# Query and key stacks stored and loaded by token halves, with the heads' values ordered value first

## The chip, the cores and the metric

The kernel runs on one core of one Trainium2 chip. Its five engines work side by side: TensorE (PE in the profile, its weight loads as PEld), VectorE (DVE), ScalarE (ACT), GpSimd (POOL) and SyncE (SP), which here issues every DMA. The metric is the device time of one launch over all 16 sequences, in microseconds; lower is better. The kernel before takes 3604.78 us (median of 3 runs, 3600.71 to 3610.52).

## The reference

The input `x` is 16 sequences of 512 tokens with 256 channels, in float32. One layer is computed per sequence:

```
x = x + attn(layernorm(x));  x = x + ffn(layernorm(x))
attn: q, k, v = x Wq.T, x Wk.T, x Wv.T        16 heads of 16 values
      q, k = layernorm over each head's 16 values, * gain + offset
      softmax(q k.T, causal) v, then Wo.T + bo
ffn:  a second causal attention (keys and values from a small latent, with rope),
      then 8 gated experts with the best 2 mixed by a router, plus one shared expert
```

The change touches the queries and keys of the first attention: after the gain (`gq`, `gk`) comes the offset (`bq`, `bk`), and then the scores `q k.T`.

## The kernel before

Everything of one sequence (a batch, `b`) stays on the core; the weights are loaded once. A program order is written out by hand for each engine, and semaphores tie the engines together. Batch `b` runs through a first attention (`a == 0`), a second one (`a == 1`) and the experts. While the experts of batch `b` run, the queries and keys of batch `b + 1` are prepared between them, so that its attention can start at once.

This preparation goes as follows, for four tiles `t` of 128 tokens. TensorE projects the tile (L669), ScalarE copies it to `qn`, and VectorE scales it by the root of the variance (L1262), multiplies by the gain (L1225) and adds the offset (L1226). TensorE turns the tile, so that the 256 query and 256 key columns lie in four groups of 128 partitions (L691). The turned tile is then split into three bfloat16 parts whose sum is the float32 value: ScalarE writes the high part (L1002), VectorE takes the rest (L1268), ScalarE writes the middle part (L1006), VectorE the low one (L1273).

Scores need products of several pairs of these parts. To get them in one matmul, a stack is built: six slots of 16 values, one part of the query in each slot and one part of the key in the same slot of the other operand, 96 partitions in all (`qkt`). Moving rows from 128 partitions of (head, value) to 16 partitions of value with 16 heads beside each other is done by DMA through a buffer in DRAM, `stash`. SyncE does that for each half of the tokens (tiles 0 and 1, then 2 and 3), in `stack_rows` (L466): it stores the high and the middle part (L457), loads three query and three key slots of the high part (L464), stores the low part, loads four slots of the middle part and two of the low one, each load behind a wait for the store that it reads. A store is 128 partitions by 4 groups by 256 tokens, a load 16 partitions by 16 heads by 256 tokens. With both, one contiguous run is 256 tokens of 2 bytes, that is 512 bytes.

TensorE starts on the scores of the next batch behind the last expert. Unit `u` is one tile `j` of query tokens for four heads; `score` (L694) waits for the first half of the stack before unit 0 and for the second half before unit 2, since unit 2 is the first to read tokens 256 and up. Each head is one matmul over `n = (j + 1) * 128` key tokens (L704) and one that adds the causal mask (L710). Behind this, VectorE takes the maxima, ScalarE the exponentials (L1018), and TensorE turns the probabilities (L721) and weighs the values (L732).

Of the kernel before, what the change touches and what calls it, by code (L numbers as in the profile page):

```python
# [34 lines left out]
H = 16  # L35
# [5 lines left out]
NM = G // M  # L41
SPLITS = 6
SD = SPLITS * D
R = 32
# [54 lines left out]
def _build(nc, ctx, dram):  # L99
# [41 lines left out]
    gam = new("gam", [P, 2, D], F32)  # L141
    bet = new("bet", [P, 2, D], F32)
    bo = new("bo", [P, C], F32)
# [22 lines left out]
    rank = new("rank", [P, NT, E], F32)  # L166
    chosen = new("chosen", [P, NT, E], F32)
    den = new("den", [P, NT], F32)
# [4 lines left out]
    comb3 = new("comb3", [P, NT, 3, E], BF16)  # L173
    crest = new("crest", [P, NT, E], F32)
    combt = new("combt", [P, L], BF16)
# [106 lines left out]
    low_ready = Signal(sem("low_ready"), NT)  # L282
    high_stored = Signal(sem("high_stored"), 2 * 16)
    mid_stored = Signal(sem("mid_stored"), 2 * 16)
    low_stored = Signal(sem("low_stored"), 2 * 16)
    stack_loaded = [Signal(sem(f"stack_loaded{half}"), 2 * SPLITS * 16) for half in range(2)]
# [86 lines left out]
    def block_copied(b, a, n):  # L373

        if acts(n):
# [17 lines left out]
    LOADS = {"qkv": 3, "const": 8, "oa": 4, "d": 2, "fold": 16, "expert": 15}  # L393

# [6 lines left out]
    def _(sp):  # L401
# [13 lines left out]
        for n, (g_, b_) in enumerate((("gq", "bq"), ("gk", "bk"))):  # L415
            load("const", gam[:, n], dram[g_].rearrange("(o d) -> o d", o=1).to_broadcast([P, D]))
            load("const", bet[:, n], dram[b_].rearrange("(o d) -> o d", o=1).to_broadcast([P, D]))
        sp.wait_ge(woa_zeroed, 1)
# [36 lines left out]
        def store_part(k, half, signal):  # L455
            tokens = slice(half * 2 * P, (half + 1) * 2 * P)
            sp.dma_start(stash[k].rearrange("(c p) l -> p c l", p=P)[:, :, tokens], part[:, k, :, tokens]).then_inc(signal.sem, 16)  # L457

        def load_slots(k, half):
            tokens = slice(half * 2 * P, (half + 1) * 2 * P)  # L460
            for first, slots in ((0, QUERY_SLOTS[k]), (H, KEY_SLOTS[k])):
                rows = stash[k][first * D:(first + H) * D].rearrange("(h d) l -> d h l", d=D)
                for s in slots:
                    sp.dma_start(qkt[s * D:(s + 1) * D, first:first + H, tokens], rows[:, :, tokens]).then_inc(stack_loaded[half].sem, 16)  # L464

        def stack_rows(b, half):  # L466
# [6 lines left out]
            sp.wait_ge(high_stored.sem, high_stored.at(b, 16 * (half + 1)))  # L473
# [3 lines left out]
            sp.wait_ge(mid_stored.sem, mid_stored.at(b, 16 * (half + 1)))  # L477
            load_slots(1, half)
            sp.wait_ge(low_stored.sem, low_stored.at(b, 16 * (half + 1)))
            load_slots(2, half)  # L480
# [133 lines left out]
    def _(pe):  # L614
# [67 lines left out]
        def turn_qk(b, t):  # L682
            pe.wait_ge(qhat_ready.sem, qhat_ready.at(b, t + 1))
            if t == 0:
                pe.wait_ge(sq_ready.sem, sq_ready.at(b, NT))
            elif t == 1:
                pe.wait_ge(v_ready.sem, v_ready.at(b, NT))
            else:
                pe.wait_ge(rest_ready.sem, rest_ready.at(b, t - 1))
            for c in range(4):  # L690
                ins = nc.tensor.transpose(bank[6 + t % 2][:, c * P:(c + 1) * P], qn[:, t, c * P:(c + 1) * P], ident[:, :])  # L691
# [52 lines left out]
        def attend(b, a, last):  # L744
# [3 lines left out]
            for u in range(UNITS):  # L748
# [3 lines left out]
                if u == 0:  # L752
                    if a == 0:
                        pe.wait_ge(down_added.sem, down_added.at(b, 0))
                        pe.wait_ge(rest_ready.sem, rest_ready.at(b, NT))
                        pe.wait_ge(high_stored.sem, high_stored.at(b, 32))
                        pe.wait_ge(mid_stored.sem, mid_stored.at(b, 32))
                        pe.wait_ge(low_stored.sem, low_stored.at(b, 32))
# [201 lines left out]
    def _(act):  # L960
# [37 lines left out]
        def high_part_qk(b, t):  # L998
            act.wait_ge(qkt_psum.sem, qkt_psum.at(b, t + 1))
            if b > 0 and t % 2 == 0:  # L1000
                act.wait_ge(high_stored.sem, high_stored.at(b - 1, 32))
            copy(part[:, 0, :, t * P:(t + 1) * P], bank[6 + t % 2].rearrange("p (c l) -> p c l", c=4)).then_inc(high_ready.sem, 1)  # L1002

        def mid_part_qk(b, t):
            act.wait_ge(rest_ready.sem, rest_ready.at(b, t + 1))
            copy(part[:, 1, :, t * P:(t + 1) * P], rest[:, t % 2]).then_inc(mid_ready.sem, 1)  # L1006

        def exps(b, a, u, part):
# [5 lines left out]
            if a == 0 and u == 1 and part == 0:  # L1014
                act.wait_ge(mid_stored.sem, mid_stored.at(b, 32))
                act.wait_ge(low_stored.sem, low_stored.at(b, 32))
            for q in range(M * part, M * part + M):
# [145 lines left out]
    def _(dve):  # L1163
# [51 lines left out]
        def first_gains(t):  # L1215
# [3 lines left out]
            dve.wait_ge(gained, t + 1)  # L1219
            tt(v, v, bet[:, :, :].unsqueeze(2).to_broadcast([P, 2, H, D]), ALU.add).then_inc(qhat_ready.sem, 1)  # L1220

        def gains(b, t):
            dve.wait_ge(qn_ready.sem, qn_ready.at(b, t + 1))
            v = qn[:, t].rearrange("p (w h d) -> p w h d", w=2, h=H)
            chain.link(tt(v, v, gam[:, :, :].unsqueeze(2).to_broadcast([P, 2, H, D]), ALU.mult))  # L1225
            tt(v, v, bet[:, :, :].unsqueeze(2).to_broadcast([P, 2, H, D]), ALU.add).then_inc(qhat_ready.sem, 1)  # L1226

# [36 lines left out]
        def rest_qk(b, t):  # L1264
            dve.wait_ge(high_ready.sem, high_ready.at(b, t + 1))
            if t >= 2:
                dve.wait_ge(low_ready.sem, low_ready.at(b, t - 1))
            tt(rest[:, t % 2], bank[6 + t % 2].rearrange("p (c l) -> p c l", c=4), part[:, 0, :, t * P:(t + 1) * P],  # L1268
               ALU.subtract).then_inc(rest_ready.sem, 1)

        def low_part_qk(b, t):
            dve.wait_ge(mid_ready.sem, mid_ready.at(b, t + 1))
            tt(part[:, 2, :, t * P:(t + 1) * P], rest[:, t % 2], part[:, 1, :, t * P:(t + 1) * P], ALU.subtract).then_inc(low_ready.sem, 1)  # L1273

# [307 lines left out]
```

## Time and profile before

| | |
|---|---|
| median of 3 runs | 3604.78 us (3600.71 to 3610.52) |
| the profiled execution, own time | 3605.54 us |
| its span | 3603.8 us |
| TensorE busy | 3270.5 us (91%), 29880 matmuls |
| VectorE busy | 2740.6 us (76%) |
| ScalarE busy | 2142.0 us (59%) |
| DMA queue of SyncE | 188608 packets, 99.21 MB, 18.1% of 16 engines' span |
| qkt loads | 384 of 128 KB, median 6.0 us to landing |
| stash stores | 96 of 256 KB, median 5.7 us to landing |

Busy time is a mean over all stages. A batch takes about 221 us, and only some 36 us of it hold the DMA traffic of the stack, so a change to that traffic is to be read from that stretch alone. "us to landing" is from the issue on SyncE until the data has landed, with whatever stood ahead of it in the queue.

### The profile page before, as it was taken

What the parts mean: (1) busy time and instruction counts of PE and PEld (TensorE: products, weight loads), DVE (VectorE), ACT (ScalarE), POOL (GpSimd) and SP (SyncE); (2) the same over time, 40 slices, a digit from 0 to 9 for tenths busy, and PEclk for the clock granted to TensorE, in tenths of its full rate; (3) what the DMA queues carried; (4) which work ended last, traced back from release to release, by engine and by line L of the source; (5) the groups of instructions that cost most, each with busy time, mean ns of one, the idle gap of its engine ahead of it and who ended that gap; (6) DMA issues with size and microseconds to landing.
All of it is one profiled execution on the core that took longest, in us unless ns stands there. A gap on an engine that the chain in (4) does not pass through costs nothing.

```text
span 3603.8 us, 78881 instructions
## 1 busy us (share of the span) xinstructions
PE 3270.5 (91%) x29880; PEld 2562.6 (71%) x29880; DVE 2740.6 (76%) x5880; ACT 2142.0 (59%) x6105; POOL 945.6 (26%) x656
## 2 busy tenths in 40 slices
PE   4998999989899898999989899899998989989898
PEld 3676776767777677776767767677676776867777
DVE  5887878777777777777777787787887878777775
ACT  3765656556565665646665466665665656566563
POOL 3340232312323222232212323023230232312220
PEclk7999999999999999999999999999999999999999
DMA  7003040120402104040040400404013040220400
GB/s 135 7 12 50 7 59 7 27 40 2 60 7 39 27 2 60 7 54 13 1 60 7 59 8 4 57 7 59 8 20 47 2 59 7 34 33 2 59 2 7
DMA packets 188985, 104.24 MB, mean 29 GB/s; under 512 B 16640, under 2 KB 188544, under 8 KB 188608
## 3 DMA queue, kind: packets, MB, share of 16 engines
q1 hardware_dynamic: 188608, 99.21, 18.1%
q8 instruction: 238, 3.90, 0.4%
q14 instruction: 139, 1.14, 0.1%
HBM read 65.62 MB, written 33.55 MB: 28 GB/s over the span
## 4 chain that ended last, share of the span: by engine, by line
PE 60%; ACT 12%; DMA 11%; DVE 10%; issue 4%; SPq 3%; POOL 1%; ACTq 0%; POOLq 0%; DVEq 0%
PE bank L721 15%; PE bank L732 9%; DMA stash<-part 8%; ACT prob L1018 7%; PE scores L708 6%; PE scores L789 4%; PE scores L709 4%; PE scores L838 4%; SPq L464 3%; PE scores L812 3%; DMA qkt<-stash 3%; PE scores L710 3%; PE bank L669 3%; PE scores L704 2%; PE bank L825 1%
## 5 line engine op out<-in xcount | busy, mean ns | idle before, releaser
L1018 ACT ACTIVATE prob<-scores,negmax 128x128 f32<-128x128 f32 (+3 forms) x2048 | 1059.6, 536 | 304.6 <-DVE negmax L1284 296.3
L1284 DVE TENSOR_REDUCE negmax<-scores 128x1 f32<-128x128 f32 (+3 forms) x2048 | 873.9, 483 | 121.8 <-PE scores L710 107.9
L721 PE MATMUL bank<-ident,prob 128*128 128x128 f32 x5120 | 739.2, 282 | 62.3 <-DVE probt L1292 40.5
L1292 DVE COPY probt<-bank 128x512 f32<-128x512 f32 x896 | 596.9, 684 | 189.4 <-PE bank L721 183.8
L721 PEld LDWEIGHTS bank<-ident,prob 128*128 128x128 f32 x5120 | 555.2, 143 | 179.2 <-issue 73.6
L710 PE MATMUL scores<-mask,ident 128*128 128x128 bf16 x2048 | 445.4, 230 | 0.0
L1018 ACT ACTIVATION_READ_ACCUMULATOR prob<-scores,negmax 128x1 f32 x2048 | 434.8, 212 | 0.0
L708 PE MATMUL scores<-khh,qt 128*128 128x256 f32 (+2 forms) x1024 | 416.2, 407 | 13.3 <-POOL kll L598 13.3
L539 POOL COPY rexp<-rsum 128x512 f32<-128x512 f32 x128 | 78.3, 612 | 1146.4 <-DVE rsum L1296 1146.4
L557 POOL TENSOR_TENSOR rq<-ssq,expo 128x32 f32<-128x32 f32 x64 | 352.3, 5523 | 72.6 <-DVE ssq L1256 47.5
L704 PE MATMUL scores<-qkt 96*128 96x128 bf16 (+3 forms) x1024 | 270.4, 323 | 98.0 <-DMA qkt<-stash 76.5
L963 ACT ACTIVATE probt<-bank 128x512 f32<-128x512 f32 x384 | 232.7, 606 | 209.4 <-PE bank L721 209.4
L544 POOL TENSOR_TENSOR otl<-onm,oth 128x512 fp32r<-128x512 f32 x96 | 122.8, 1280 | 882.5 <-ACT oth L963 882.5
L838 PE MATMUL scores<-xth,wgu 128*128 128x512 f32 x1152 | 336.6, 414 | 0.0
L709 PE MATMUL scores<-kll,qt 128*128 128x256 f32 (+2 forms) x1024 | 331.3, 324 | 0.0
L710 PEld LDWEIGHTS scores<-mask,ident 128*128 128x128 bf16 x2048 | 204.8, 100 | 136.3 <-issue 110.3
L862 PE MATMUL bank<-wd,hidh 128*128 128x256 f32 x1152 | 222.1, 292 | 29.4 <-DVE hidl L1470 29.4
L838 PEld LDWEIGHTS scores<-xth,wgu 128*128 128x128 f32 x1152 | 216.3, 190 | 41.7
L704 PEld LDWEIGHTS scores<-qkt 96*128 96x128 bf16 x1024 | 104.9, 103 | 190.6 <-ACT prob L1018 79.4
L708 PEld LDWEIGHTS scores<-khh,qt 128*128 128x128 f32 x1024 | 203.0, 198 | 18.8 <-POOL kll L598 17.1
L862 PEld LDWEIGHTS bank<-wd,hidh 128*128 128x128 f32 x1152 | 185.4, 195 | 38.4 <-ACT hidh L963 33.7
L732 PE MATMUL bank<-probt,va 128*32 128x128 f32 x5120 | 196.6, 281 | 0.0
(185 smaller groups left out, 6023.7 us busy)
## 6 DMA issues: line engine op xcount, KB each, us to landing
qkt<-stash SPq DMA_DIRECT2D x384, 128.0 KB, 6.0
stash<-part SPq DMA_DIRECT2D x96, 256.0 KB, 5.7
x_in<-in_x_rows SPq DMA_DIRECT2D x16, 512.0 KB, 3.9
out_rows<-x SPq DMA_DIRECT2D x16, 512.0 KB, 6.5
r_d<-in_wd SPq DMA_DIRECT2D x1, 1024.0 KB, 7.4
r_gu<-in_wg SPq DMA_DIRECT2D x2, 512.0 KB, 4.5
r_gu<-in_wu SPq DMA_DIRECT2D x2, 512.0 KB, 5.6
r_wob<-in_wo SPq DMA_DIRECT2D x4, 128.0 KB, 5.2
```

What stands on the lines that cost most here:

```text
L557: nc.gpsimd.tensor_tensor(rq[:, s], ssq[:, s], expo[:, 0:1].to_broadcast([P, 2 * H]), ALU.pow).then_inc(rq_ready.sem, 1)
L704: mm(bank[q][:, 0:n], qkt[:, h, j * P:(j + 1) * P], qkt[:, H + h, 0:n], start=True, stop=False)
L708: mm(bank[q][:, 0:m], tok, khh[:, 0:m], start=True, stop=False)
L709: mm(bank[q][:, 0:m], tok, kll[:, 0:m], start=False, stop=False)
L710: ins = mm(bank[q][:, n - P:n], ident16[:, :], mask16[:, :], start=False, stop=True)
L721: ins = nc.tensor.transpose(bank[4 + n % 2][:, q * P:(q + 1) * P], prob[:, u % 2, q, i * P:(i + 1) * P], ident[:, :])
L732: ins = mm(bank[6][q * HP:(q + 1) * HP, j * P:(j + 1) * P], val, probt[:, u % 2, i, q * P:(q + 1) * P], start=i == 0, stop=i == j)
L838: ins = mm(bank[2 * s + w][:, :], wgu[:, w_, e, k, w * I:(w + 1) * I], XT[x_][:, k], start=m == 0 and k == 0, stop=m == 2 and k == KC - 1)
L862: ins = mm(bank[4 + t // 2][:, (t % 2) * C:(t % 2 + 1) * C], (hidh, hidl)[x_][:, s, t * P:(t + 1) * P], wd[:, w_, e], start=e == 0 and m = ...
L1018: nc.scalar.activation(prob[:, u % 2, q, 0:n], bank[q][:, 0:n], ACT.Exp, bias=negmax[:, a, u, q:q + 1], accum_out=sums[:, a, u, q:q + 1]). ...
L1284: nc.vector.tensor_reduce(negmax[:, a, u, M * part:M * part + M], scores[:, M * part:M * part + M, 0:n], axis=AX.X, op=ALU.max, negate=Tru ...
L1292: nc.vector.tensor_copy(probt[:, u % 2, i], bank[4 + n % 2][:, :]).then_inc(probt_dve.sem, 1)
```

## The change

`qkt`, `part` and `stash` get the token half as a dimension of its own. The offset's addition on VectorE no longer writes its result in place: it writes the columns of each group of 128 as (value, head) instead of (head, value), into the tile in front (`qp` for tile 0), so that after TensorE's turn a partition is `value * 8 + head`. A store is now two DMAs (queries, keys) whose rows are 512 elements, 1 KB; a load is 16 rows of 8 heads by 2 groups by 256 tokens, 8 KB each. The score matmul over more than 256 key tokens becomes two, since the halves no longer lie beside each other. Some tiles share memory with others (`chosen`, `crest`), which moves no instruction.

```diff
-    qkt = new("qkt", [SD, 2 * H, L], BF16)
+    qkt = new("qkt", [SD, 2, 2 * H, HALF], BF16)
...
+    qp = at("qp", [P, 2 * C], F32, o + 10240)
-    part = at("part", [P, 3, 4, L], BF16, o + 12288)
+    part = at("part", [P, 3, 2, 4, HALF], BF16, o + 12288)
...
-    stash = nc.dram_tensor("stash", (3, 4 * P, L), BF16, kind="Internal").ap()
+    stash = nc.dram_tensor("stash", (3, 2, 2, P, 2 * HALF), BF16, kind="Internal").ap()
...
+    def by_value(t):
+        return qp if t == 0 else qn[:, t - 1]
...
         def store_part(k, half, signal):
-            tokens = slice(half * 2 * P, (half + 1) * 2 * P)
-            sp.dma_start(stash[k].rearrange("(c p) l -> p c l", p=P)[:, :, tokens], part[:, k, :, tokens]).then_inc(signal.sem, 16)
+            for w in range(2):
+                sp.dma_start(stash[k, half, w], part[:, k, half, 2 * w:2 * w + 2].rearrange("p c l -> p (c l)")).then_inc(signal.sem, 16)
 
         def load_slots(k, half):
-            tokens = slice(half * 2 * P, (half + 1) * 2 * P)
-            for first, slots in ((0, QUERY_SLOTS[k]), (H, KEY_SLOTS[k])):
-                rows = stash[k][first * D:(first + H) * D].rearrange("(h d) l -> d h l", d=D)
+            for w, slots in ((0, QUERY_SLOTS[k]), (1, KEY_SLOTS[k])):
                 for s in slots:
-                    sp.dma_start(qkt[s * D:(s + 1) * D, first:first + H, tokens], rows[:, :, tokens]).then_inc(stack_loaded[half].sem, 16)
+                    sp.dma_start(qkt[s * D:(s + 1) * D, half, w * H:(w + 1) * H].rearrange("d h l -> d (h l)"),
+                                 stash[k, half, w].rearrange("(d h) l -> d (h l)", d=D)).then_inc(stack_loaded[half].sem, 16)
...
                 if a == 0:
-                    mm(bank[q][:, 0:n], qkt[:, h, j * P:(j + 1) * P], qkt[:, H + h, 0:n], start=True, stop=False)
+                    at_ = h % 8 * 2 + h // 8
+                    tok = qkt[:, j // 2, at_, j % 2 * P:(j % 2 + 1) * P]
+                    mm(bank[q][:, 0:min(n, HALF)], tok, qkt[:, 0, H + at_, 0:min(n, HALF)], start=True, stop=False)
+                    if n > HALF:
+                        mm(bank[q][:, HALF:n], tok, qkt[:, 1, H + at_, 0:n - HALF], start=False, stop=False)
...
         def gains(b, t):
...
             chain.link(tt(v, v, gam[:, :, :].unsqueeze(2).to_broadcast([P, 2, H, D]), ALU.mult))
-            tt(v, v, bet[:, :, :].unsqueeze(2).to_broadcast([P, 2, H, D]), ALU.add).then_inc(qhat_ready.sem, 1)
+            tt(by_value(t)[:, 0:2 * C].rearrange("p (c d h) -> p c h d", c=4, d=D), qn[:, t].rearrange("p (c h d) -> p c h d", c=4, d=D),
+               bet[:, :, :].unsqueeze(2).to_broadcast([P, 4, P // D, D]), ALU.add).then_inc(qhat_ready.sem, 1)
```

On SyncE, the preparation of one half (here the second half of a batch, from the stores of its high and middle part to the loads of the low one) stood so before:

```order
L457 DMA stash<-part 128x4x256 [waits high_ready,stack_loaded1]
L457 DMA stash<-part 128x4x256 [waits mid_ready]
L464 DMA qkt<-stash 16x16x256 [waits high_stored]
L464 DMA qkt<-stash 16x16x256 x5
L457 DMA stash<-part 128x4x256 [waits low_ready]
L464 DMA qkt<-stash 16x16x256 [waits mid_stored]
L464 DMA qkt<-stash 16x16x256 x3
L464 DMA qkt<-stash 16x16x256 [waits low_stored]
L464 DMA qkt<-stash 16x16x256
```

and stands so now:

```order
L465 DMA stash<-part 128x512 [waits high_ready,stack_loaded1]
L465 DMA stash<-part 128x512
L465 DMA stash<-part 128x512 [waits mid_ready]
L465 DMA stash<-part 128x512
L470 DMA qkt<-stash 16x4096 [waits high_stored]
L470 DMA qkt<-stash 16x4096 x5
L465 DMA stash<-part 128x512 [waits low_ready]
L465 DMA stash<-part 128x512
L470 DMA qkt<-stash 16x4096 [waits mid_stored]
L470 DMA qkt<-stash 16x4096 x3
L470 DMA qkt<-stash 16x4096 [waits low_stored]
L470 DMA qkt<-stash 16x4096
```

Three issues more per half, no load less and none elsewhere; two of the three stand ahead of the first load.

On TensorE, unit 2 of the first attention (the wait for the second half of the stack and two of the four heads) was before:

```order
L704 MATMUL scores<-qkt 128x384 [waits prob_ready,stack_loaded1]
L710 MATMUL scores<-mask_67,ident_66 128x128
L704 MATMUL scores<-qkt 128x384 [waits prob_ready]
L710 MATMUL scores<-mask_67,ident_66 128x128
L704 MATMUL scores<-qkt 128x384 [waits prob_ready]
```

and is now:

```order
L713 MATMUL scores<-qkt 128x256 [waits prob_ready,stack_loaded1]
L715 MATMUL scores<-qkt 128x128
L721 MATMUL scores<-mask_67,ident_66 128x128
L713 MATMUL scores<-qkt 128x256 [waits prob_ready]
L715 MATMUL scores<-qkt 128x128
```

The wait stands where it stood; one matmul per head is added in the units of tiles 2 and 3. On VectorE no row moves: the addition keeps its place behind the gain.

## Rows read from the trace of the kernel before

**Rows 1.** The page: the chain that ended last, shares by engine.

```profile
PE 60%; ACT 12%; DMA 11%; DVE 10%; issue 4%; SPq 3%; POOL 1%; ACTq 0%; POOLq 0%; DVEq 0%
```

**Rows 2.** Waits of TensorE: us in total, times, longest.

```profile
PE scores L704 <- DMA qkt<-stash: 76.5, 17, 5.5
```

**Rows 3.** Timeline of TensorE around one wait: start, us, instruction [idle before].

```profile
733.92 0.66 PE L721 MATMUL bank<-ident,prob 128*128 128x128 f32 x4 [0.69 <-DVE x L1491]
740.11 0.50 PE L704 MATMUL scores<-qkt 96*128 96x384 bf16 x1 [5.53 <-DMA qkt<-stash]
...
748.68 0.22 PE L704 MATMUL scores<-qkt 96*128 96x128 bf16 x1
748.74 0.22 PE L710 MATMUL scores<-mask,ident 128*128 128x128 bf16 x1
...
751.84 0.27 PE L704 MATMUL scores<-qkt 96*128 96x256 bf16 x1
751.95 0.22 PE L710 MATMUL scores<-mask,ident 128*128 128x128 bf16 x1
...
754.56 0.33 PE L704 MATMUL scores<-qkt 96*128 96x384 bf16 x1
754.72 0.22 PE L710 MATMUL scores<-mask,ident 128*128 128x128 bf16 x1
```

**Rows 4.** Windows there: length, busy by engine, granted clock, DMA share, GB/s.

```profile
735.00:740.00 5.00, 0.00 (x0) 0.00 (x0) 0.91 (x2) 1.29 (x6) 0.00 (x0) 0.82 1.16 162
740.00:744.00 4.00, 3.89 (x23) 2.60 (x24) 2.29 (x5) 2.36 (x8) 0.00 (x0) 0.50 0.09 29
```

**Rows 5.** Chain of waits in the same batch, its DMA pieces: start, us, what.

```profile
710.28 8.30 DMA stash<-part
...
719.49 4.49 DMA stash<-part
...
726.81 6.53 DMA stash<-part
...
733.70 6.36 DMA qkt<-stash
```

**Rows 6.** Timeline of SyncE in the same batch.

```profile
703.95 3.20 SPq L457 DMA_DIRECT2D stash<-part  x2
707.19 3.05 SPq L464 DMA_DIRECT2D qkt<-stash  x6
...
719.49 0.94 SPq L457 DMA_DIRECT2D stash<-part  x2
```

**Rows 7.** Timeline of ScalarE: the middle part of tile 1, unit 1's exponentials.

```profile
706.13 0.63 ACT L963 ACTIVATE part<-rest 128x512 bf16<-128x512 f32 x1 [2.25 <-DVE rest L1268]
...
734.36 0.47 ACT L1018 ACTIVATE prob<-scores,negmax 128x256 f32<-128x256 f32 x1 [1.80 <-DVE negmax L1284]
```

**Rows 8.** Windows as in rows 4: two within the loads, one among weight loads.

```profile
711.00:715.00 4.00, 4.00 (x27) 3.51 (x26) 3.30 (x7) 2.12 (x4) 0.00 (x0) 1.00 1.24 112
728.00:731.00 3.00, 2.07 (x21) 2.03 (x22) 2.21 (x5) 0.69 (x2) 0.00 (x0) 1.00 1.23 107
...
26.50:29.50 3.00, 2.35 (x12) 1.89 (x12) 0.87 (x2) 1.52 (x4) 3.00 (x1) 1.00 1.17 317
```

**Rows 9.** Groups of VectorE's instructions: busy us, mean ns, idle before.

```profile
L1226 DVE TENSOR_TENSOR qn<-qn,bet 128x512 f32<-128x512 f32 x60 | 41.5, 692 | 2.0
L1411 DVE TENSOR_TENSOR tb<-scores,sinq 128x128 f32<-128x128 f32 x128 | 35.9, 281 | 0.0
L1435 DVE TENSOR_TENSOR x<-x,xp 128x1024 f32<-128x1024 f32 x16 | 19.5, 1216 | 0.0
L1440 DVE TENSOR_TENSOR lg<-scores,ebias 128x32 f32<-128x32 f32 x16 | 3.1, 192 | 9.1 <-PE scores L920 9.1
```

**Rows 10.** Timeline of VectorE, 702 to 707 us, without gaps between.

```profile
702.15 0.69 DVE L1226 TENSOR_TENSOR qn<-qn,bet 128x512 f32<-128x512 f32 x1
...
706.78 1.10 DVE L1225 TENSOR_TENSOR qn<-qn,gam 128x512 f32<-128x512 f32 x1
```

**Rows 11.** The loads of line 464, over the whole span.

```profile
DMA to landing us min/median/max: 3.0/6.0/9.1
```

More of the change, by code:

```diff
@@ L42 @@
 SPLITS = 6
+HALF = L // 2
+STORES = 2
 SD = SPLITS * D
@@ L141, in _build @@
     gam = new("gam", [P, 2, D], F32)
-    bet = new("bet", [P, 2, D], F32)
+    bet = new("bet", [P, 4, D], F32)
     bo = new("bo", [P, C], F32)
@@ L166, in _build @@
     rank = new("rank", [P, NT, E], F32)
-    chosen = new("chosen", [P, NT, E], F32)
+    chosen = lg
     den = new("den", [P, NT], F32)
@@ L173, in _build @@
     comb3 = new("comb3", [P, NT, 3, E], BF16)
-    crest = new("crest", [P, NT, E], F32)
+    crest = lsh
     combt = new("combt", [P, L], BF16)
@@ L282, in _build @@
     low_ready = Signal(sem("low_ready"), NT)
-    high_stored = Signal(sem("high_stored"), 2 * 16)
-    mid_stored = Signal(sem("mid_stored"), 2 * 16)
-    low_stored = Signal(sem("low_stored"), 2 * 16)
+    high_stored = Signal(sem("high_stored"), 2 * STORES * 16)
+    mid_stored = Signal(sem("mid_stored"), 2 * STORES * 16)
+    low_stored = Signal(sem("low_stored"), 2 * STORES * 16)
     stack_loaded = [Signal(sem(f"stack_loaded{half}"), 2 * SPLITS * 16) for half in range(2)]
@@ L416, in _ @@
             load("const", gam[:, n], dram[g_].rearrange("(o d) -> o d", o=1).to_broadcast([P, D]))
-            load("const", bet[:, n], dram[b_].rearrange("(o d) -> o d", o=1).to_broadcast([P, D]))
+            for c in (2 * n, 2 * n + 1):
+                load("const", bet[:, c], dram[b_].rearrange("(o d) -> o d", o=1).to_broadcast([P, D]))
         sp.wait_ge(woa_zeroed, 1)
@@ L472, in stack_rows @@
             store_part(1, half, mid_stored)
-            sp.wait_ge(high_stored.sem, high_stored.at(b, 16 * (half + 1)))
+            sp.wait_ge(high_stored.sem, high_stored.at(b, STORES * 16 * (half + 1)))
             load_slots(0, half)
@@ L476, in stack_rows @@
             store_part(2, half, low_stored)
-            sp.wait_ge(mid_stored.sem, mid_stored.at(b, 16 * (half + 1)))
+            sp.wait_ge(mid_stored.sem, mid_stored.at(b, STORES * 16 * (half + 1)))
             load_slots(1, half)
-            sp.wait_ge(low_stored.sem, low_stored.at(b, 16 * (half + 1)))
+            sp.wait_ge(low_stored.sem, low_stored.at(b, STORES * 16 * (half + 1)))
             load_slots(2, half)
@@ L755, in attend @@
                         pe.wait_ge(rest_ready.sem, rest_ready.at(b, NT))
[L756 to L758 removed]
+                        pe.wait_ge(high_stored.sem, high_stored.at(b, 2 * STORES * 16))
+                        pe.wait_ge(mid_stored.sem, mid_stored.at(b, 2 * STORES * 16))
+                        pe.wait_ge(low_stored.sem, low_stored.at(b, 2 * STORES * 16))
                     else:
@@ L1000, in high_part_qk @@
             if b > 0 and t % 2 == 0:
-                act.wait_ge(high_stored.sem, high_stored.at(b - 1, 32))
-            copy(part[:, 0, :, t * P:(t + 1) * P], bank[6 + t % 2].rearrange("p (c l) -> p c l", c=4)).then_inc(high_ready.sem, 1)
+                act.wait_ge(high_stored.sem, high_stored.at(b - 1, 2 * STORES * 16))
+            copy(part[:, 0, t // 2, :, t % 2 * P:(t % 2 + 1) * P], bank[6 + t % 2].rearrange("p (c l) -> p c l", c=4)).then_inc(high_ready.sem, 1)
         def mid_part_qk(b, t):
             act.wait_ge(rest_ready.sem, rest_ready.at(b, t + 1))
-            copy(part[:, 1, :, t * P:(t + 1) * P], rest[:, t % 2]).then_inc(mid_ready.sem, 1)
+            copy(part[:, 1, t // 2, :, t % 2 * P:(t % 2 + 1) * P], rest[:, t % 2]).then_inc(mid_ready.sem, 1)
         def exps(b, a, u, part):
@@ L1225, in gains @@
             chain.link(tt(v, v, gam[:, :, :].unsqueeze(2).to_broadcast([P, 2, H, D]), ALU.mult))
-            tt(v, v, bet[:, :, :].unsqueeze(2).to_broadcast([P, 2, H, D]), ALU.add).then_inc(qhat_ready.sem, 1)
+            tt(by_value(t)[:, 0:2 * C].rearrange("p (c d h) -> p c h d", c=4, d=D), qn[:, t].rearrange("p (c h d) -> p c h d", c=4, d=D),
+               bet[:, :, :].unsqueeze(2).to_broadcast([P, 4, P // D, D]), ALU.add).then_inc(qhat_ready.sem, 1)
         def tile_stats(stage, src, t):
@@ L1267, in rest_qk @@
                 dve.wait_ge(low_ready.sem, low_ready.at(b, t - 1))
-            tt(rest[:, t % 2], bank[6 + t % 2].rearrange("p (c l) -> p c l", c=4), part[:, 0, :, t * P:(t + 1) * P],
+            tt(rest[:, t % 2], bank[6 + t % 2].rearrange("p (c l) -> p c l", c=4), part[:, 0, t // 2, :, t % 2 * P:(t % 2 + 1) * P],
                ALU.subtract).then_inc(rest_ready.sem, 1)
@@ L1272, in low_part_qk @@
             dve.wait_ge(mid_ready.sem, mid_ready.at(b, t + 1))
-            tt(part[:, 2, :, t * P:(t + 1) * P], rest[:, t % 2], part[:, 1, :, t * P:(t + 1) * P], ALU.subtract).then_inc(low_ready.sem, 1)
+            tt(part[:, 2, t // 2, :, t % 2 * P:(t % 2 + 1) * P], rest[:, t % 2], part[:, 1, t // 2, :, t % 2 * P:(t % 2 + 1) * P], ALU.subtract).then_inc(low_ready.sem, 1)
         def copy_q(b, n):
```

8 lines of the change are left out of this document (4 added, 4 removed).

## The prediction

> **What bounds the kernel now.** I began with the chain of work that ended last [rows 1]: most of it is TensorE, but 11% is DMA, on an engine that is elsewhere far from busy. The waits of TensorE say where that bites: 76.5 us of idle time, in 17 pieces of at most 5.5 us, are the score matmul waiting for the loads of the stack [rows 2]. I then followed one batch. TensorE turns the last probabilities that it has until 734.58 (733.92 + 0.66) and starts unit 2's scores at 740.11 [rows 3]. Nothing but the stack holds it: unit 1's first exponential ends at 734.83 [rows 7], so with the stack there it would start at about 734.9. That is 5.2 us per batch. There is a second price: in the idle stretch the granted clock falls, and from 740 to 744 it is 0.50, the 1.2 GHz level [rows 4]; nearly all of these 4 us are busy, so they cost up to 2 us more. A change to the stack is therefore worth at most about 7 us in each of 15 batch changes, and any microsecond by which the last load lands later is paid in full.
>
> What sets the landing? The chain of waits shows four DMA pieces one behind the other: the low part's store of the first half (8.30 us), the high part's store of the second (4.49), its low part's store (6.53) and the last loads (6.36) [rows 5]. A store of 256 KB takes so long because it stands behind loads in the same queue. And the loads are slow: inside them the DMA engines are covered all the time (share 1.23 and 1.24) and yet move only 107 to 112 GB/s [rows 8]. From 707 to 740 us the 24 loads of 128 KB (3.1 MB) fill the queues almost without a break; at 110 GB/s they alone need 28.6 us.
>
> **The change part by part.** *Runs of 8 KB instead of 512 bytes.* This would pay if each run had a price. The trace holds a comparison: among the weight loads, from 26.5 to 29.5 us, the experts' first matrices come in, also from DRAM and also in runs of 512 bytes (128 floats of a row), but into 128 partitions. They move at 317 GB/s at the same DMA share [rows 8]. So runs of 512 bytes are not what holds the stack's loads at 110; what differs is that each load writes into 16 partitions only. The change keeps 16 partitions, the 24 loads, their bytes and their order. Per engine even the order of the bytes is as before: 8 KB in a row into one partition. I take the loads at no gain and no loss; the bounds are a loss of 5% (the lower end of the measured 107 to 112) and the gain of the first rival.
>
> The Trainium skill (SBUF — State Buffer, Door 1: The DMA port swizzle) says the same from the chip's side: DMA bandwidth goes by how many of 16 ports the partitions reach, partitions 0..15 reach four, and 104 GB/s were measured for them. By that figure the 24 loads need 30.2 us whatever their runs, 1.6 us more than at 110, and this change cannot shorten them. By a price per run they would shorten threefold; the weight loads' 317 GB/s at 512 bytes stand against that.
>
> *Two issues for each store.* An issue holds SyncE for about 0.5 us (3.05 us for six, 0.94 for two [rows 6]). SyncE is the gate: the middle part of tile 1 is done at 706.76 [rows 7], the store behind it goes out at once, and the first load follows at 707.19. One more issue stands there: 0.49 us. It may be hidden, since the store's own data fills the queue for most of a microsecond (256 KB at 317 GB/s is 0.83 us), and the two that precede the second half's loads may add as much again. Bounds 0 and 0.98, taken 0.49. The extra issues of the low part's stores are hidden, because those stores wait behind six loads in the queue anyway.
>
> *The offset's addition.* It writes single floats 32 bytes apart, 512 of them. VectorE is on the path here: from 702 to 707 us it has no gap [rows 10], and the rest of tile 1, which the middle part waits for, comes behind the additions of tiles 0, 1 and 2. So three times the extra time of this instruction shifts the whole train of loads. No row shows such a write. The lower bound is nothing: L1411 writes with a step of 8 bytes, and against L1440 its 96 extra columns cost 89 ns, 0.93 ns each, the plain rate [rows 9]. The upper bound is two slots per element, what 1024 columns cost in L1435: 1.22 us, 0.52 more than the 0.69 of L1226 [rows 9]. The nearest row of a hindered access is the gain of tile 3, beside GpSimd's work: 1.10 us, 0.41 more [rows 10]. I take 0.41, so 1.23 us per batch, bounds 0 and 1.57.
>
> Here the Trainium skill (Vector Engine (DVE) Microarchitecture Reference, Measured stream behaviour on trn2) speaks against the change: a port keeps its rate only while elements come in pairs of adjacent words, and an output that stepped 24 words took 2.50 ns per column. By that figure the addition grows by 0.75 us, the batch by 2.9 us in all, and the kernel comes to about 3650. The trace agrees only in part, since by the rule L1411 should pay too and does not.
>
> *Score matmuls.* Per batch, 32 more on TensorE. The spacing from L704 to the mask is 0.06, 0.11 and 0.16 us for 128, 256 and 384 columns [rows 3]; 256 + 128 make 0.17. About 0.005 us each, 0.16 per batch, on the path; bounds 0 and 0.06 each (a whole matmul of 128 columns), 1.9 per batch. I take the spacing, since weight loads lie beside other matmuls there.
>
> *What moves beside it.* VectorE's delay also makes the experts late on TensorE, by 1 to 2 us at the end. That is covered: TensorE then idles 5.5 us for the stack. If the loads came early, this cover would be gone.
>
> **The sum.** Per batch 1.23 + 0.49 + 0.16 = 1.88 us; sixteen times (15 batch changes and the first build-up) 30 us. The profiled execution took 3605.54 us, 0.8 above the median, so it is the same state: 3605.5 + 30 is 3635.6, and against the median 3635. With all bounds low it is 3605, with VectorE's and SyncE's high 16 x 2.71 = 43, 3648. A loss of 5% on the loads would add 1.4 us per batch, 23 in all.
>
> **The rivals.**
> *The price is per run after all (faster).* Loads then take an issue's time. Placed on the rows: middle part at 708.0 (with VectorE's 1.23), two issues, six loads until 711.9, low stores, four loads until 714.9, low landing 4.5 us behind its issue [rows 5] at 716.9, two loads, four store issues until 719.9, landing 722.9, six loads, the low stores until 726.8, landing 730.8, two loads, landing 3.0 [rows 11] behind: 735. TensorE would idle 0.1 to 1 us instead of 5.2, and the clock would not fall: 4.6 + 2.0 - 0.16 = 6.4 us by 15, 96 us, 3509. For it speaks that the engines are covered while little moves; against it, the weight loads in 512-byte runs.
> *A tenth off the loads (slightly faster).* Fewer descriptors start sooner and leave fewer gaps: 24 x 0.12 = 2.9 us off, 1.88 on, 1 us by 15: 3590. The idle stretch would still be 4 us, so the clock would still fall. For it: four DMA latencies stand in the chain. Against: share 1.23 leaves no gap to close.
> *VectorE writes at its plain rate.* Then 0.65 us remain, 10 us in all: 3615, the edge of what can be told.
> *Heavier than my bounds.* VectorE pays more than two slots, and the delayed middle part holds up ScalarE's next silu in its queue, on which TensorE waits; or the loads lose 5%. 3650 to 3670.
> That the change does not do what it says, I hold for unlikely: the rows of SyncE's order show 16x4096.
>
> **How the numbers follow.** About 0.3%, 11 us, is what can be told from no change. Forecast 46% (slower). Plain-rate VectorE 16%, half of it over the edge. A tenth off 16%, half faster, half the same. Price per run 12%, faster. Heavier 10%, slower. That gives faster 0.20, same 0.16, slower 0.64. The range from 3585 to 3662 leaves out the price per run, the lower tail of a tenth off and the heaviest cases, about 19 in 100. The likeliest case's own range is 3605 to 3648.
>
> **What would show it.** In the profile after: GB/s inside the loads near 110 again, if I am right, and over 200 if the price was per run. The offset's addition near 1.1 us. TensorE's idle time before unit 2's scores, 5.2 us per batch now, near 7, and the stretch at 0.50 clock behind it as long as before. Score matmuls of 256 + 128 columns at 0.17 us. I am wrong if the idle time shrinks.

## The result

| | before | after |
|---|---|---|
| median | 3605.36 us of 4 runs (3600.71 to 3610.52) | 3571.89 us of 4 runs (3571.57 to 3577.68) |
| ratio to before, 95% interval | 1 | 0.9913 (0.9901 to 0.9924) |
| profiled span | 3603.8 us | 3569.8 us |

The changed kernel is 0.9% faster. The forecast, 3635 us, had the wrong sign, and the time lies below its range.

The page of the kernel after: span, busy time by engine, DMA, the chain's shares by engine, and the DMA issues of the stack (KB each, median us to landing).

```profile
span 3569.8 us, 80003 instructions
PE 3263.7 (91%) x30392; PEld 2602.3 (73%) x30392; DVE 2760.8 (77%) x5880; ACT 2136.2 (60%) x6105; POOL 960.0 (27%) x656
DMA packets 74077, 104.33 MB, mean 29 GB/s; under 512 B 18464, under 2 KB 67488, under 8 KB 67552
q1 hardware_dynamic: 73696, 99.23, 14.5%
PE 55%; DVE 16%; ACT 12%; DMA 8%; issue 5%; SPq 3%; POOL 1%; ACTq 0%; POOLq 0%; DVEq 0%
qkt<-stash SPq DMA_DIRECT2D x384, 128.0 KB, 5.2
stash<-part SPq DMA_DIRECT2D x192, 128.0 KB, 4.2
```

Nearly the same bytes (99.23 MB for 99.21) went in 73696 packets instead of 188608, and the packets took 14.5% of 16 engines' span instead of 18.1%. In the chain, DMA fell from 11% to 8% and VectorE rose from 10% to 16% [rows 1].

The waits of TensorE (us in total, times, longest):

```profile
PE scores L713 <- DMA qkt<-stash: 38.5, 16, 4.2
PE bank L651 <- DMA bo<-in_bo: 19.7, 1, 19.7
PE bank L873 <- DVE hidl L1483: 28.9, 16, 1.8
```

The stall in front of the scores has halved: 76.5 us before, up to 5.5 each [rows 2], and 38.5 now, about 2.4 each. The second row is TensorE's wait at the start for `bo`, the last of the constants. Before, it was shorter:

```profile
PE bank L644 <- DMA bo<-in_bo: 16.3, 1, 16.3
```

The offset is now loaded in four DMAs rather than two, ahead of `bo`, and what follows starts 3.4 us later. In the third row TensorE waits for VectorE inside the experts.

SyncE's timeline in the same batch as in [rows 6] (start, us, instructions):

```profile
700.89 4.49 SPq L465 DMA_DIRECT2D stash<-part  x4
705.42 2.76 SPq L470 DMA_DIRECT2D qkt<-stash  x6
708.23 0.89 SPq L465 DMA_DIRECT2D stash<-part  x2
709.16 6.11 SPq L470 DMA_DIRECT2D qkt<-stash  x6
715.38 1.83 SPq L465 DMA_DIRECT2D stash<-part  x4
720.76 2.63 SPq L470 DMA_DIRECT2D qkt<-stash  x6
723.43 0.89 SPq L465 DMA_DIRECT2D stash<-part  x2
724.38 5.91 SPq L470 DMA_DIRECT2D qkt<-stash  x6
```

and the chain there, with the end of the stall on TensorE (start, us, what):

```profile
694.87 1.23 DVE qn L1238
...
708.69 5.80 DMA stash<-part
...
715.78 4.96 DMA stash<-part
...
723.90 5.60 DMA stash<-part
...
729.87 4.98 DMA qkt<-stash
734.90 0.28 PE scores L713
735.18 0.06 PE scores L715
735.24 0.07 PE scores L721
```

These are the four DMA pieces of [rows 5] again, and three of the four are shorter: 5.80 for 8.30, 5.60 for 6.53, 4.98 for 6.36 us (the second is 4.96 for 4.49). From the first load's issue to the first score of unit 2 it was 740.11 - 707.19 = 32.9 us [rows 3, 6], and it is 734.90 - 705.42 = 29.5 us.

TensorE's idle pieces in that stretch, from its timeline:

```profile
726.53 0.47 PE L873 MATMUL bank<-wd,hidh 128*128 128x256 f32 x2 [1.81 <-DVE hidl L1483]
...
733.05 0.66 PE L732 MATMUL bank<-ident,prob 128*128 128x128 f32 x4 [0.69 <-DVE x L1504]
...
734.90 0.28 PE L713 MATMUL scores<-qkt 96*128 96x256 bf16 x1 [1.20 <-DMA qkt<-stash]
```

In this batch the stall is 1.2 us (733.71 to 734.90), where it was 5.2 to 5.5. It is one of the short ones: over the 14 batch changes of the table below, TensorE's idle time just ahead of this matmul is 2.1 us in the mean, against 4.4 before.

Windows of the kernel after (length, busy by engine, granted clock, DMA share, GB/s): two in which hardly anything but loads runs, one of the low clock, two behind the stall, one behind the next batch's stall.

```profile
714.00:717.00 3.00, 3.00 (x20) 2.67 (x19) 2.49 (x4) 1.36 (x3) 0.00 (x0) 1.00 1.02 131
...
724.00:727.00 3.00, 1.19 (x10) 0.88 (x9) 1.74 (x3) 1.65 (x2) 0.00 (x0) 1.00 0.94 110
...
727.50:731.00 3.50, 3.50 (x22) 3.40 (x22) 1.62 (x5) 1.66 (x9) 0.00 (x0) 0.52 1.18 220
...
735.00:740.00 5.00, 4.89 (x62) 3.76 (x62) 4.71 (x10) 4.49 (x16) 0.00 (x0) 1.00 0.12 41
740.00:744.00 4.00, 3.47 (x51) 2.84 (x50) 3.65 (x10) 3.44 (x15) 0.61 (x1) 1.00 0.01 2
...
952.90:956.30 3.40, 3.40 (x25) 2.57 (x26) 1.95 (x4) 2.25 (x8) 0.00 (x0) 0.50 0.05 17
```

The loads move 131 GB/s at a DMA share of 1.02 in the first window and 110 at 0.94 in the second, where it was 107 to 112 at 1.23 and 1.24 [rows 8]. By share and rate a byte now holds the engines a quarter to a third less (0.78 and 0.85 of share per 100 GB/s, 1.11 and 1.15 before). The rate rises by less than that, because the engines' share falls too. In the third window the granted clock is 0.52, near the 1.2 GHz level: it fell behind the 1.81 us of idle time in the experts. From 735 to 744, behind the stall, it is 1.00, where before it was 0.50 there [rows 4]. That holds for 5 of the 14 batch changes. Behind the other 9 the clock still falls to 0.50, for 3.4 us each, as the last window shows behind the next stall. Before, it was low behind all 14, for 3.4 to 6.0 us. In the 10 us behind the stall that makes 2.2 us at the low level in the mean, against 4.7.

VectorE's addition of the offset, in its two forms (busy us, mean ns, idle before):

```profile
L1238 DVE TENSOR_TENSOR qn<-qn,bet 128x512 f32<-128x512 f32 x45 | 54.4, 1208 | 1.5
L1238 DVE TENSOR_TENSOR qp<-qn,bet 128x512 f32<-128x512 f32 x15 | 18.1, 1208 | 0.5
```

It takes 1.21 us, 0.52 more than the 0.69 of [rows 9].

**Where the time went.** Four marks were read from TensorE's and SyncE's timelines at 14 batch changes: A, the first gate matmul of the experts; the first load of the stack; C, the first score of unit 2. D is the first matmul that projects the first attention's output (`scores<-woa,oth`). A whole batch goes from A to the next A. Means in us:

| | A to first load | first load to C | C to D | whole batch |
|---|---|---|---|---|
| before | 25.12 | 32.44 | 52.50 | 220.68 |
| after | 26.69 | 29.24 | 51.59 | 218.05 |
| difference | +1.57 | -3.20 | -0.91 | -2.63 |

So the first load goes out later, as forecast, the train of 24 loads is 3.2 us shorter, which was not forecast, and 0.9 us come back behind it, where the clock is low for 2.2 us instead of 4.7. Fifteen times 2.63 are 39.5 us off; 3.4 us later at the start leave 36, and the span fell by 34.0.

### The profile page after: what moved, and what is told of

The parts are those of the page before. It is cut to its first block, busy times and chain, and to the rows that moved or that the text cites. A ratio compares the mean times of both kernels' runs of the same rounds, so it can differ in the third digit from the quotient of the medians.

```text
span 3569.8 us, 80003 instructions
## 1 busy us (share of the span) xinstructions
PE 3263.7 (91%) x30392; PEld 2602.3 (73%) x30392; DVE 2760.8 (77%) x5880; ACT 2136.2 (60%) x6105; POOL 960.0 (27%) x656
## 3 DMA queue, kind: packets, MB, share of 16 engines
q1 hardware_dynamic: 73696, 99.23, 14.5%
## 4 chain that ended last, share of the span: by engine, by line
PE 55%; DVE 16%; ACT 12%; DMA 8%; issue 5%; SPq 3%; POOL 1%; ACTq 0%; POOLq 0%; DVEq 0%
PE bank L732 15%; PE bank L743 9%; ACT prob L1029 7%; DMA stash<-part 6%; PE scores L719 6%; PE scores L800 4%; PE scores L720 4%; PE scores L823 3%; PE scores L721 3%; SPq L470 2%; PE scores L849 2%; DMA qkt<-stash 2%; PE scores L713 2%; PE bank L676 2%; PE bank L836 1%
## 5 line engine op out<-in xcount | busy, mean ns | idle before, releaser
L564 POOL TENSOR_TENSOR rq<-ssq,expo 128x32 f32<-128x32 f32 x64 | 363.1, 5692 | 75.7 <-DVE ssq L1269 50.7
L713 PE MATMUL scores<-qkt 96*128 96x256 bf16 (+1 forms) x1024 | 235.8, 269 | 61.5 <-DMA qkt<-stash 38.5
L720 PEld LDWEIGHTS scores<-kll,qt 128*128 128x128 f32 x1024 | 196.5, 192 | 0.0
```

The costliest lines, as they stand in the source:

```text
L564: nc.gpsimd.tensor_tensor(rq[:, s], ssq[:, s], expo[:, 0:1].to_broadcast([P, 2 * H]), ALU.pow).then_inc(rq_ready.sem, 1)
L713: mm(bank[q][:, 0:min(n, HALF)], tok, qkt[:, 0, H + at_, 0:min(n, HALF)], start=True, stop=False)
```

## The experiments

Two theories stood against each other on the loads. P: the 16 partitions that a load writes set its speed and its run length does not matter; then the gain must come from elsewhere. R: the run length matters even so. The clock, the addition, the issues, the stores and the order of the loads were tried beside them. Times are medians. Ratios are to the kernel before, which ran again beside each experiment (medians 3602.28 to 3606.91 us).

**e1: the loads of before, spread over the partitions.** Slot `s` goes to partitions `s`, `s + 6`, `s + 12`, ... instead of 16 neighbours; runs stay 512 bytes.

```diff
-    sp.dma_start(qkt[s * D:(s + 1) * D, first:first + H, tokens], rows[:, :, tokens]).then_inc(stack_loaded[half].sem, 16)
+    sp.dma_start(qkt[s:SD:SPLITS, first:first + H, tokens], rows[:, :, tokens]).then_inc(stack_loaded[half].sem, 16)
```

> The kernel before, with one edit: slot s of the stack lies in partitions s, s + 6, s + 12 ... instead of 16 in a row; runs of 512 bytes as before. Theory P (the loads are held by the few ways into 16 neighbouring partitions): the loads leave about 110 GB/s for over 200, the last load lands about 5 us earlier per batch, the stall of 76.5 us goes and the clock stays up; 3510 to 3540 us. Theory R (each run of 512 bytes has a price on the engine): nothing changes, 3600 to 3610 us and 110 GB/s.

Measured: 3517.38 us (3516.59 to 3518.19), 0.9755 (0.974 to 0.9769). The wait of TensorE that is left, and the page's row of the queue:

```profile
PE scores L704 <- DMA qkt<-stash: 3.6, 1, 3.6
```

```profile
q1 hardware_dynamic: 188608, 99.21, 9.8%
```

SyncE's timeline at the first loads of one batch, and a window in which only loads run:

```profile
693.25 3.83 SPq L464 DMA_DIRECT2D qkt<-stash  x6
```

```profile
707.00:709.00 2.00, 2.00 (x15) 1.89 (x15) 1.19 (x2) 1.12 (x2) 0.00 (x0) 1.00 0.67 200
```

As many packets of the same length take 9.8% of the engines' span instead of 18.1%, the loads run at 200 GB/s and the stall is gone but for one piece. The 16 neighbouring partitions are what held the loads; that half of the prediction was right. Now the loads go about as fast as they are issued: 3.83 us for six is 0.64 each, and 128 KB in 0.64 us are 205 GB/s. This is the fastest of all kernels run, 88 us under before and 55 under after.

**e2: the change with runs of 512 bytes.** `qkt` gets two more columns per head and half, so that a load no longer falls into one run per partition.

```diff
-    qkt = new("qkt", [SD, 2, 2 * H, HALF], BF16)
+    qkt = new("qkt", [SD, 2, 2 * H, HALF + 2], BF16)
...
-    sp.dma_start(qkt[s * D:(s + 1) * D, half, w * H:(w + 1) * H].rearrange("d h l -> d (h l)"),
-                 stash[k, half, w].rearrange("(d h) l -> d (h l)", d=D)).then_inc(stack_loaded[half].sem, 16)
+    sp.dma_start(qkt[s * D:(s + 1) * D, half, w * H:(w + 1) * H, 0:HALF],
+                 stash[k, half, w].rearrange("(d h) (c l) -> d (h c) l", d=D, c=2)).then_inc(stack_loaded[half].sem, 16)
```

> The changed kernel with the loads alone put back to runs of 512 bytes: each head's 256 tokens are padded by 4 bytes in the stack, so that the same 16 partitions are written in pieces of 512 bytes; stores, order, offset's addition and matmuls as changed. Theory P: run length does not matter, 3565 to 3580 us as the changed kernel. Theory R: the 3.2 us per batch by which the train of loads became shorter are lost again, 3610 to 3640 us, and the loads move at about 110 GB/s.

Measured: 3674.87 us (3673.3 to 3682.66), 1.019 (1.0173 to 1.0207). Its wait, and a window in which only loads run:

```profile
PE scores L713 <- DMA qkt<-stash: 92.7, 17, 6.0
```

```profile
748.00:753.00 5.00, 4.34 (x40) 4.01 (x40) 3.34 (x8) 2.14 (x9) 0.00 (x0) 1.00 1.29 105
```

The rate and the share are about those of before again. From first load to C it takes 35.31 us, 6.1 more than after. Theory P alone would have left the time at that of after; it falls, and R stands: among 16 neighbouring partitions the run length counts. How much is not clean here. The time lies 35 us above the range expected of R, and 35.31 is also 2.9 more than before, whose runs are as short. Three things differ from before besides: the source is read in another order, the pieces lie 516 bytes apart in the stack instead of 1024, and an issue takes 0.63 us instead of 0.51. Which of them makes the 2.9 us was not tried.

**e3: the change with the addition written in order.** Everything else stays. The kernel leaves out the order by value, so its scores are not the layer's; no instruction moves by that.

```diff
-    tt(by_value(t)[:, 0:2 * C].rearrange("p (c d h) -> p c h d", c=4, d=D), qn[:, t].rearrange("p (c h d) -> p c h d", c=4, d=D),
+    tt(by_value(t)[:, 0:2 * C].rearrange("p (c h d) -> p c h d", c=4, d=D), qn[:, t].rearrange("p (c h d) -> p c h d", c=4, d=D),
```

> The changed kernel, whose offset's addition writes contiguously (so the stack holds the heads' values in another order than the scores assume). Both theories: the addition falls from 1.21 to 0.69 us, the first load is issued 1.6 us earlier per batch, and 15 x 1.6 = 23 us go: about 3548 us. If less, the addition was partly hidden behind TensorE's experts.

Measured: 3561.39 us (3555.21 to 3562.83), 0.9874 (0.9859 to 0.9888). The first load goes out 1.08 us earlier than in after, not the 3 x 0.52 = 1.56 that three additions cost on VectorE; the batch is 0.59 us shorter. The addition's price on the path is about 10 us of the 3572, less than half of the 23 expected.

**e4: the change, spread over the partitions.**

```diff
-    sp.dma_start(qkt[s * D:(s + 1) * D, half, w * H:(w + 1) * H].rearrange("d h l -> d (h l)"),
+    sp.dma_start(qkt[s:SD:SPLITS, half, w * H:(w + 1) * H].rearrange("d h l -> d (h l)"),
                  stash[k, half, w].rearrange("(d h) l -> d (h l)", d=D)).then_inc(stack_loaded[half].sem, 16)
```

> The changed kernel with slot s of the stack in partitions s, s + 6, s + 12 ... Theory P: the loads pass 200 GB/s, the stall of 38.5 us goes, 3525 to 3545 us. Theory R: the loads are as fast as in the changed kernel, 3565 to 3580 us.

Measured: 3536.49 us (3534.51 to 3537.4), 0.9807 (0.9792 to 0.9822); one wait for the stack is left.

```profile
PE scores L713 <- DMA qkt<-stash: 4.2, 1, 4.2
```

This is 19 us slower than e1, which differs by runs of 512 bytes and by the lack of the change. So once the partitions are spread the long runs bring the kernel nothing, since no wait for loads is left to shorten, and what remains of the change is its costs: 0.97 us per batch, mostly in the experts (51.52 us against 50.60 in e1), and the later start. From C to D both take the same (51.15 and 51.17), so 32 more score matmuls cost nothing that can be seen.

A window of e4 in which only loads run:

```profile
701.00:704.00 3.00, 3.00 (x18) 2.50 (x17) 3.00 (x6) 0.00 (x0) 0.00 (x0) 1.00 0.67 219
```

That is 0.31 of share per 100 GB/s with runs of 8 KB, against 0.34 in e1's window with runs of 512 bytes. So a byte hardly holds the engines less by the longer runs here, where it did by a quarter to a third among neighbours.

**e5 and e7: the order of the loads.** After and before, with another order of the loads. The table lists them as (queries 0 or keys 1, slot), one row per part. Slots 0 and 2 count as one group, 1 and 3 as one, 4 and 5 as one each, and loads of one group stand behind one another where they can. The question was whether loads of different groups overlap, and whether long runs only help them to.

```diff
+    LOAD_ORDER = (((0, 0), (0, 2), (1, 0), (0, 1), (1, 3), (1, 5)), ((0, 3), (1, 1), (0, 4), (1, 4)), ((0, 5), (1, 2)))
...
-            for w, slots in ((0, QUERY_SLOTS[k]), (1, KEY_SLOTS[k])):
-                for s in slots:
+            for w, s in LOAD_ORDER[k]:
```

In e7 the loop is changed in the same way.

> The changed kernel with the loads of each part in another order: those that write neighbouring groups of 16 partitions behind the same ways (partitions 0-15 and 32-47; 16-31 and 48-63; 64-79 twice) stand next to each other, five such pairs in twelve loads instead of one. Theory O (a long run lets an engine work on two loads at once, which helps where the two go to different partitions' ways): the loads fall to about 110 GB/s, the train grows by 2 to 3 us, 3605 to 3640 us. Theory D (a run has a price on the engine, whatever stands next): 3565 to 3580 us.

> The kernel before (runs of 512 bytes) in the load order of e5_after_same. Theory O with long runs only: an engine that works through short runs gains nothing from the neighbour, 3600 to 3612 us. If short runs overlap too, only less: 3620 to 3650 us.

Measured: e5 3614.46 us (3609.54 to 3620.02), 1.0036 (1.0025 to 1.0046); e7 3628.64 (3626.49 to 3628.99), 1.0071 (1.0056 to 1.0086). In e5:

```profile
PE scores L713 <- DMA qkt<-stash: 70.3, 17, 4.9
```

The order alone undoes the gain: from first load to C, e5 takes 31.32 us (+2.1 to after) and e7 33.98 (+1.5 to before). So the order counts, with long runs and with short ones: loads of one group behind one another take longer. That neighbours of different groups overlap is the likely reading, but no view here shows it. In this order long runs still save 33.98 - 31.32 = 2.7 of the 3.2 us, which speaks against a better overlap as the source of most of their gain. It does not rule it out, since 6 of the 11 pairs of neighbours in this order are still of different groups (10 in the order of after).

**e6: the change, with neighbours of different groups.** The same edit with another table.

```diff
+    LOAD_ORDER = (((0, 0), (0, 1), (0, 2), (1, 3), (1, 0), (1, 5)), ((0, 3), (0, 4), (1, 1), (1, 4)), ((0, 5), (1, 2)))
```

> The changed kernel with the loads in an order in which no two neighbours share their ways (one pair did). Theory O: a little faster, 3560 to 3571 us. Theory D: 3565 to 3580 us, no difference.

Measured: 3563.55 us (3561.31 to 3572.45), 0.9896 (0.9881 to 0.9911), 8 us under after. That is not clear of noise: the interval overlaps that of after (0.9901 to 0.9924), and from first load to C the profiled execution, the slowest of the four, shows 29.31 us, as after does. Parting the last pair of one group brought nothing that can be told.

**e8: before with the strided addition alone,** and with the two more loads of the offset at the start, which the excerpt does not show. The scores still take the old order, so they are not the layer's; no instruction moves by that.

```diff
-            tt(v, v, bet[:, :, :].unsqueeze(2).to_broadcast([P, 2, H, D]), ALU.add).then_inc(qhat_ready.sem, 1)
+            tt(by_value(t).rearrange("p (c d h) -> p c h d", c=4, d=D), qn[:, t].rearrange("p (c h d) -> p c h d", c=4, d=D),
+               bet[:, :, :].unsqueeze(2).to_broadcast([P, 4, P // D, D]), ALU.add).then_inc(qhat_ready.sem, 1)
```

> The kernel before with the offset's addition alone as changed (columns by value, so the stack holds the heads' values in another order than the scores assume), and the two more loads of the offset. All theories: the addition takes 1.21 us, the first load is issued 1.1 to 1.6 us later, 15 times that and about 3.5 us in the build-up: 3622 to 3634 us.

Measured: 3623.9 us (3621.18 to 3625.56), 1.0058 (1.0041 to 1.0075). The first load goes out 1.10 us later and the train stays (32.58), so the costs that the prediction put on VectorE are real: 18.5 us over the median of before, 21.6 over that of the runs beside it, some 3 of them from the start.

**e9: the change with one store per part and loads in runs of 4 KB.**

```diff
-    stash = nc.dram_tensor("stash", (3, 2, 2, P, 2 * HALF), BF16, kind="Internal").ap()
+    stash = nc.dram_tensor("stash", (3, 2, 2, 2, P, HALF), BF16, kind="Internal").ap()
...
-            for w in range(2):
-                sp.dma_start(stash[k, half, w], part[:, k, half, 2 * w:2 * w + 2].rearrange("p c l -> p (c l)")).then_inc(signal.sem, 16)
+            sp.dma_start(stash[k, half].rearrange("w c p l -> p (w c) l"), part[:, k, half]).then_inc(signal.sem, 16)
...
-    sp.dma_start(qkt[s * D:(s + 1) * D, half, w * H:(w + 1) * H].rearrange("d h l -> d (h l)"),
-                 stash[k, half, w].rearrange("(d h) l -> d (h l)", d=D)).then_inc(stack_loaded[half].sem, 16)
+    sp.dma_start(qkt[s * D:(s + 1) * D, half, w * H:(w + 1) * H].rearrange("d (c h) l -> d c (h l)", c=2),
+                 stash[k, half, w].rearrange("c (d h) l -> d c (h l)", d=D)).then_inc(stack_loaded[half].sem, 16)
...
-                    at_ = h % 8 * 2 + h // 8
+                    at_ = h
```

> The changed kernel with one store per part again (512-byte rows, three issues less per half) and loads in two runs of 4 KB per partition instead of one of 8 KB. If the gain lies in the loads' long runs, it is kept at 4 KB and half a microsecond per batch of issues is saved: 3555 to 3572 us. If it lies in the stores' 1 KB rows, the loss is 2 to 3 us per batch: 3605 to 3625 us.

Measured: 3552.87 us (3545.66 to 3555.54), 0.9862 (0.9847 to 0.9877), 19 us under after and just under the 3555 expected. Its wait and its queue:

```profile
PE scores L712 <- DMA qkt<-stash: 24.5, 13, 3.0
```

```profile
q1 hardware_dynamic: 102880, 99.22, 14.5%
```

From first load to C: 29.13 us, as in after, with stores in rows of 512 bytes again. So the 3.2 us lie in the loads' runs, not in the stores' 1 KB rows, and 4 KB are long enough. The nearest kernel with loads in runs of 512 bytes is e8: it has the same addition and stores in the same short rows, and its train takes 32.58 us. The source order differs between the two as well, but e2 reads in the order of after and is slow all the same. With fewer issues the first load goes out 0.46 us earlier than in after, and the batch is 0.75 us shorter, 11 us in 15. Some 4 us more lie ahead of the first experts; their cause stays open.

**e10: before, with TensorE kept busy through the stall.** Sixteen matmuls of 512 columns whose result nobody reads, ahead of unit 2's scores.

```diff
+                    if a == 0 and u == 1 and b > 0:
+                        keep_busy(16, 6)
```

> The kernel before with 16 matmuls of 512 columns without a reader ahead of unit 2's scores, in the stall for the stack (3.4 us at 2.4 GHz). If the stretch at 0.50 clock behind the stall costs what the stages say (0.9 to 1.3 us per batch), it goes and 14 to 20 us with it: 3583 to 3592 us; the stall itself stays. If the clock is not the price, 3600 to 3610 us.

Measured: 3575.25 us (3572.26 to 3580.53), 0.9929 (0.9914 to 0.9944). Timeline of TensorE around one wait:

```profile
733.54 3.62 PE L650 MATMUL bank<-combt,ident 128*128 128x512 bf16 x16
...
738.45 0.34 PE L704 MATMUL scores<-qkt 96*128 96x384 bf16 x1 [1.29 <-DMA qkt<-stash]
```

and the window behind it:

```profile
738.50:744.00 5.50, 5.33 (x56) 3.31 (x56) 5.12 (x10) 4.52 (x14) 0.00 (x0) 1.00 0.02 7
```

From first load to C nothing changes (32.41 us), but from C to D it takes 1.61 us less than before. The granted clock stays at 1.00 behind 11 of the 14 stalls, and the low stretch in the 10 us behind them is 0.7 us in the mean instead of 4.7. So the clock behind the stall costs about 1.7 us per batch: 27.5 us in all against the runs of before beside it, more than the 14 to 20 expected, and most of what the whole change brings.

**e11: before, with each store as two DMAs.**

```diff
-            sp.dma_start(stash[k].rearrange("(c p) l -> p c l", p=P)[:, :, tokens], part[:, k, :, tokens]).then_inc(signal.sem, 16)
+            for w in range(2):
+                c = slice(2 * w, 2 * w + 2)
+                sp.dma_start(stash[k].rearrange("(c p) l -> p c l", p=P)[:, c, tokens], part[:, k, c, tokens]).then_inc(signal.sem, 16)
```

> The kernel before with each store as two DMAs (queries, keys), rows of 512 bytes as before. By the prediction's term one issue of 0.49 us per batch stands on the path: 3608 to 3616 us; if it is hidden, 3600 to 3607 us.

Measured: 3602.18 us (3596.8 to 3608.23), 1.0004 (0.9994 to 1.0013). The first load goes out 0.53 us later and the train is 0.57 us shorter: no price.

## Why the prediction was wrong, point by point

*What bounds the kernel: right.* The stall before unit 2 and the clock behind it were where the time could go or come from. Removing the stall (e1) was worth 88 us, 5.6 us of each batch (220.68 to 215.09), within the 7 named; filling it (e10) gave 1.7 us per batch, within the 2 named.

*"I take the loads at no gain and no loss": this step failed.* The train became 3.2 us shorter, and the idle time shrank from 76.5 us to 38.5, which the prediction had named as the sign that it is wrong. The weight loads show that runs of 512 bytes do not hold the engines to 110 GB/s when 128 partitions take them [rows 8]. I read this as if it held for 16 neighbouring partitions too, and it does not: e2, e9 and the pair e5 and e7 show that the run length counts there, while with spread partitions it hardly does (e4 against e1). A row taken under one limit was carried to a place under another. The Trainium skill (SBUF — State Buffer, Door 1: The DMA port swizzle) gives 104 GB/s for partitions 0..15; the estimate from it was 30.2 us for the 24 loads, whatever their runs. The trace agrees that neighbouring partitions mean slow loads (107 to 112 GB/s, against 200 in e1, which also writes 16 partitions a load), but not that this fixes their rate: 16 neighbours a load moved up to 131 GB/s in long runs.

*The rival "a tenth off the loads" was the right one.* It had 2.9 us against the 3.2 measured, and 16%. It gave fewer gaps as the cause, where the windows show less engine time per byte and a lower share. It also said that the clock would still fall, and that came true behind 9 of the 14 stalls. Neither it nor the forecast, which expected the low stretch to be as long as before, took the clock into the sum: the low stretch went from 4.7 to 2.2 us in the mean, and the 0.9 us from C to D are about half of what the clock costs there (e10: 1.6).

*The offset's addition: 1.21 us, the upper bound.* I took 1.10, from the nearest hindered row. Three times 0.52 are 1.56 us, of which 1.08 to 1.10 reach the first load (e3, e8); 1.23 was taken. The Trainium skill (Vector Engine (DVE) Microarchitecture Reference, Measured stream behaviour on trn2) gives 2.50 ns per column for an output that steps 24 words. Here the step is 8 words, and it is less: without the part that does not depend on the columns (281 ns for 128 and 1216 for 1024 make 1.04 ns a column and 148 ns beside it [rows 9]) the 512 columns cost about 2.1 ns each.

*Two issues per store: 0.49 us taken, 0 measured.* e11 shows why: the first load goes out later, and the train takes as much less. The lower bound was the right end. So some 0.5 of the 3.2 us that the train lost may be this alone; e9, with one store per part, gained 3.3 without it.

*Score matmuls: right.* 0.16 us were allowed per batch, and none can be seen between e4 and e1.

*The experts, late but covered: right in after.* They end 0.7 us later (1 to 2 were named), under the stall. The warning was right too: in e4, without the stall, this delay is what the change costs.

*Not in the sum:* the two more loads of the offset at the start, 3.4 us, which the wait for `bo` shows. Over the other runs that wait is 18.4 to 20.6 us with these loads and 16.2 to 17.6 without, so one pair of runs tells the price only to a microsecond or two.

With 3.2 off for the loads, 0.9 off for the clock and 1.57 on, the sum would have been 2.5 us off per batch, 38 in 15, and with 3.4 on at the start 35 off: 3571.

## What to carry to other kernels

Before the run length of a DMA, look at which partitions it writes: a partition step of 6 brought 88 us here, where runs sixteen times as long, with the costs that came with them, brought 34. A comparison row settles a question only if it stands under the same limit as the place in question. A stall of TensorE had a second price here in the granted clock behind it, so shortening one can return more than the time that it removes, and filling one returns part of it at once.

## What the runs showed of the hardware

- Loads into 16 neighbouring partitions speed up with their runs: 105 to 112 GB/s with 512 bytes, 110 to 131 with 8 KB, in the windows shown; with a partition step of 6 the same bytes move at 200 GB/s in runs of 512 and 219 in runs of 8 KB, about as fast as they are issued. Why the run length matters among neighbours, and hardly when partitions are spread, stays open.
- The order of the loads in one queue is worth 1.5 to 2.1 us per 24 of them (e5, e7), though their bytes and runs are the same.
- Where TensorE was kept busy through the stall (e10), the granted clock stayed at 1.00 behind 11 of 14 stalls, and C to D took 1.6 us less; before, it was 0.50 behind every stall for 3.4 to 6.0 us.
- An issue's time on SyncE depends on the shape: 0.46 us for after's loads (2.76 for six), 0.64 with the partition step.
- VectorE writing float32 at steps of 32 bytes takes 1.21 us for 512 columns instead of 0.69, while a step of 8 bytes cost nothing [rows 9].
